# First group of heads of a causal attention: another route for its stacked operands, another order of its maxima, shift rows and V products

## The diff under test

Group 0's stacks are copied from SBUF to SBUF by 18 DMAs of 32 KB each (15 issued by SyncE, 3 by ScalarE); the rows of q and k are reordered in the weights so that its 32 rows lie together. The other 12 heads still go through DRAM, and their transfers are issued after those. Group 0's maxima are 12 banks, six for heads 0 and 1, then six for heads 2 and 3, each with a shift row of its own; the pairs of exact scores are reordered to suit. TensorE issues 15 banks of maxima ahead of the first exact scores instead of 19, and 10 idle matmuls instead of 13. Group 0's four V products follow its last exact scores in one stretch, with a bank of maxima after each. VectorE adds the bias to the first part of q. GpSimd masks the keys of groups 1 to 3, which ScalarE did.

```diff
-THREE_BANKS = 27
+THREE_BANKS = 25
 LATE_PAIR = 14
 SHIFT_TURN = 2
-SHIFT_AFTER = 2
+SHIFT_AFTER = (4, 3, 3)
+FIRST_MAXIMA = ((3, 0, 1), (3, 1, 1), (2, 0, 1), (2, 1, 1), (1, 0, 2), (0, 0, 2),
+                (3, 2, 1), (3, 3, 1), (2, 2, 1), (2, 3, 1), (1, 2, 2), (0, 2, 2))
+FIRST_PAIRS = (0, 2, 1, 3, 4)
 WEIGH_AFTER = ((9, 0), (11, 1), (12, 3), (13, 2))
+FIRST_WEIGH_AFTER = 9
 OUTPUTS_AFTER = 18
+LAST_SHIFT_TURN = 25
...
-WARM_STACKS = (1, 5)
-LEAD = 8
+WARM_STACKS = (1, 3)
+LEAD = 3
...
+        def first_stack(queue, made, stack, i, which, place, row):
+
+            rows = slice((place * PARTS + row) * HD, (place * PARTS + row + 1) * HD)
+            queue.wait_ge(made, i + 1)
+            queue.dma_start(stack[rows, 0:HG], qkp[0:HG * HD, i, which, :]).then_inc(a_spread[0], 16)
+
+        def first_queries(queue, i):
+            for place in range(PARTS):
+                first_stack(queue, a_pq, Q, i, 0, place, i)
+
+        def first_keys(queue, i):
+            for place in range(PARTS):
+                first_stack(queue, a_pk, K, i, 1, place, (i - place) % PARTS)
...
+            for i in range(PARTS):
+                first_queries(sp, i)
+                if i < PARTS - 1:
+                    first_keys(sp, i)
...
-                sp.dma_start(q_dram[i].rearrange("d h s -> (d h) s"), qkp[:, i, 0, :]).then_inc(a_kept[0][i], 16)
+                sp.dma_start(q_dram[i].rearrange("d h s -> (d h) s"), qkp[HG * HD:, i, 0, :]).then_inc(a_kept[0][i], 16)
...
+            def other_keys(g):
+
+                nc.gpsimd.tensor_scalar(k_in_group[:, g, :], qkp[:, 0, 1, :], w["in_group"][:, g:g + 1], None, ALU.mult)\
+                    .then_inc(a_other_keys, 1)
...
+            pool.wait_ge(loaded["p6"], 16)
+            pool.wait_ge(a_pk, 1)
+            for g in range(1, G):
+                other_keys(g)
+            for part, needs in ((1, 2), (0, 3), (2, 4), (3, 5)):
+                drop_later_keys(0, part, needs)
...
-                    act.wait_ge(a_q, 1)
-                nc.scalar.activation(qkp[:, i, 0, :], ps[:, 0, :], ACT.Identity, bias=w["bq"]).then_inc(a_pq, 1)
-                if i:
-                    act.wait_ge(a_rk, i)
...
+            first_keys(act, PARTS - 1)
+
+            def first_shift(n):
+
+                act.wait_ge(a_st, n + 1)
+                nc.scalar.activation(first_shp[:, n, :], ps[0:HG * T // 2, 7, n * P:(n + 1) * P], ACT.Copy, scale=-1.0)\
+                    .then_inc(a_sh, 1)
+                act.wait_ge(a_sh, n + 1)
+                heads = slice(n * HG // 2, (n + 1) * HG // 2)
+                act.dma_start(Q[KQ:KS, heads].rearrange("o h (t s) -> o (h t) s", t=T), first_shp[:, n, :])\
+                    .then_inc(a_first_shifted[n], 16)
+
+            first_shift(0)
...
+            first_shift(1)
...
+            def first_shift_turn(n):
+                pe.wait_ge(a_md, (n + 1) * len(FIRST_MAXIMA) // 2)
+                pe.wait_ge(a_xT, 2)
+                if n:
+                    pe.wait_ge(a_sh, 1)
+                heads = slice(n * HG // 2, (n + 1) * HG // 2)
+                mm(ps[0:HG * T // 2, 7, n * P:(n + 1) * P], mx[:, heads].rearrange("p h t -> p (h t)"), ident[:]).then_inc(a_st, 1)
...
-                    pe.wait_ge(a_spread[g], 16 * 2 * PARTS)
-                    pe.wait_ge(a_shifted[g], 16)
+                    pe.wait_ge(a_spread[g], 16 * 2 * PARTS if g else 16 * 2 * PARTS * PARTS)
+                    if g:
+                        pe.wait_ge(a_shifted[g], 16)
+                    else:
+                        pe.wait_ge(a_first_shifted[0], 16)
+                if n == NEXP // 2 - 1:
+                    pe.wait_ge(a_first_shifted[1], 16)
...
-                pe.wait_ge(a_sel, 4 * g + (1, 3, 4, 3)[key_tile])
+                pe.wait_ge(a_sel, 4 * g + ((1, 3, 4, 3) if g else (2, 3, 4, 3))[key_tile])
+                if key_tile == 0 and g == 0:
+                    pe.wait_ge(a_md, THREE_BANKS)
...
-            next_maxima(NMAX - 2)
-            for n in range(LEAD):
+            next_maxima(6)
+            first_shift_turn(0)
+            for n in range(len(FIRST_MAXIMA) - 8 + LEAD):
                 next_maxima(1)
                 keep_warm(WARM_STACKS[0], 3)
+            first_shift_turn(1)
             keep_warm(WARM_STACKS[1], 3)
             for n in range(G * NEXP + 10):
                 if n < G * NEXP:
                     exp_scores(*divmod(n, NEXP))
                     next_maxima(1)
-                if n == NMAX * (G - 1) - LEAD + 1:
+                if n == LAST_SHIFT_TURN:
                     shift_turn(G - 1)
+                if n == FIRST_WEIGH_AFTER:
+                    next_maxima(1)
+                    for _, key_tile in WEIGH_AFTER:
+                        weigh(0, key_tile)
+                        next_maxima(1)
                 for lag, key_tile in WEIGH_AFTER:
                     g, j = divmod(n - lag, NEXP)
-                    if j == 0 and 0 <= g < G:
+                    if j == 0 and 0 < g < G:
...
+            dve.wait_ge(a_q, 1)
+            nc.vector.tensor_scalar(qkp[:, 0, 0, :], ps[:, 0, :], w["bq"], None, ALU.add).then_inc(a_pq, 1)
+            dve.wait_ge(a_pq, 1)
             queries_in_place(0)
             dve.wait_ge(a_pk, 1)
             nc.vector.tensor_scalar(k_in_group[:, 0, :], qkp[:, 0, 1, :], w["in_group"][:, 0:1], None, ALU.mult)\
                 .then_inc(a_km, 1)
-            for v in range(1, HG):
-                queries_in_place(v)
+            queries_in_place(1)
...
+                    if not g and k == len(FIRST_MAXIMA) // 2:
+                        for v in (2, 3):
+                            queries_in_place(v)
...
+    head = np.concatenate([np.tile(np.arange(HG), HD), np.tile(np.arange(HG, H), HD)])
+    part = np.concatenate([np.repeat(np.arange(HD), HG), np.repeat(np.arange(HD), H - HG)])
```

More of the change, by code:

```diff
@@ L75, with maxima_before, maxima_of, bank_of_maxima @@
 }
-def bank_of_maxima(k):
+def maxima_before(g):
+    return NMAX * g + len(FIRST_MAXIMA) - NMAX if g else 0
+def maxima_of(g):
+    return maxima_before(g + 1) - maxima_before(g)
+def bank_of_maxima(g, k):
+    if not g:
+        return FIRST_MAXIMA[k]
     return (3 - k // HG, k % HG, 1) if k < 2 * HG else (1, 2 * (k - 2 * HG), 2) if k < NMAX - 1 else (0, 0, 4)
@@ L85, in maxima_in, with pair_at @@
     return 4 + n % 3 if n < THREE_BANKS else 4 + n % 2
+def pair_at(g, place):
+    return place if g else FIRST_PAIRS[place]
 def exps_in(pair):
@@ L179, in build @@
         Q, K = sb("Q", [P, H, S], BF16), sb("K", [P, H, S], BF16)
-        q_dram = nc.dram_tensor("q_parts", (PARTS, HD, H, S), BF16).ap()
-        k_dram = nc.dram_tensor("k_parts", (K_PLACES, HD, H, S), BF16).ap()
+        q_dram = nc.dram_tensor("q_parts", (PARTS, HD, H - HG, S), BF16).ap()
+        k_dram = nc.dram_tensor("k_parts", (K_PLACES, HD, H - HG, S), BF16).ap()
         V = sb("V", [P, T, H, VW])
@@ L184, in build @@
         shp = sb("shp", [HG * T, G, P], BF16)
+        first_shp = sb("first_shp", [HG * T // 2, 2, P], BF16)
         probs = sb("probs", [P, 2, NEXP, 512])
@@ L219, in build @@
         a_shifted = [sem(f"a_shifted{g}") for g in range(G)]
+        a_first_shifted = [sem(f"a_first_shifted{n}") for n in range(2)]
         a_mx, a_md, a_st, a_sh, a_sc, a_ex, a_sel = sems("a_mx a_md a_st a_sh a_sc a_ex a_sel")
+        a_other_keys = sem("a_other_keys")
         a_av, a_ot, a_otr, a_on = sems("a_av a_ot a_otr a_on")
@@ L262, in keep_k, with shift @@
                 sp.dma_start(k_dram[i:K_PLACES:PARTS].rearrange("n d h s -> (d h) n s"),
-                             qkp[:, i, 1, :].unsqueeze(1).to_broadcast([P, places, S])).then_inc(a_kept[1][i], 16)
+                             qkp[HG * HD:, i, 1, :].unsqueeze(1).to_broadcast([P - HG * HD, places, S])).then_inc(a_kept[1][i], 16)
             def spread_q(g, i):
-                if g == 0 and i == 0:
+                if g == 1 and i == 0:
                     for j in range(PARTS):
                         sp.wait_ge(a_kept[0][j], 16)
-                heads = slice(g * HG, (g + 1) * HG)
-                sp.dma_start(Q[i * PARTS * HD:(i + 1) * PARTS * HD, heads],
+                heads = slice((g - 1) * HG, g * HG)
+                sp.dma_start(Q[i * PARTS * HD:(i + 1) * PARTS * HD, g * HG:(g + 1) * HG],
                              q_dram[:, :, heads].rearrange("j d h s -> (j d) (h s)")).then_inc(a_spread[g], 16)
             def spread_k(g, i):
-                if g == 0 and i == 0:
+                if g == 1 and i == 0:
                     for j in range(PARTS):
                         sp.wait_ge(a_kept[1][j], 16)
-                heads = slice(g * HG, (g + 1) * HG)
-                sp.dma_start(K[i * PARTS * HD:(i + 1) * PARTS * HD, heads],
+                heads = slice((g - 1) * HG, g * HG)
+                sp.dma_start(K[i * PARTS * HD:(i + 1) * PARTS * HD, g * HG:(g + 1) * HG],
```

(107 more changed lines are left out.)

1 line of the change is left out of this document (removed).

## The program it belongs to

```python
def _L1_attn_ref(x, Wq, bq, Wk, bk, Wv, bv):      # 16 heads of 8 features
    inv_scale = 1.0 / math.sqrt(hd)
    q = jnp.einsum('bse,hde->bshd', x, Wq) + bq
    k = jnp.einsum('bse,hde->bshd', x, Wk) + bk
    v = jnp.einsum('bse,hde->bshd', x, Wv) + bv
    mask = jnp.triu(jnp.full((s, s), -jnp.inf, dtype=x.dtype), k=1)
    scores = (jnp.einsum('bqhd,bkhd->bhqk', q, k) + mask) * inv_scale
    attn = jax.nn.softmax(scores, axis=-1)
    return jnp.einsum('bhqk,bkhd->bqhd', attn, v).reshape(b, s, h * hd)
```

## Where the time went without the edit

| | |
|---|---|
| time, median of 3 | 117.72 us (116.95 to 117.83) |
| profiled execution | 117.9 us, span of its slowest core 116.2 us |
| attention stage | about 40 to 89 us of the span |
| TensorE busy | 101.8 us (88%) |
| VectorE busy | 73.3 us (63%) |
| ScalarE busy | 58.0 us (50%) |
| GpSimd busy | 25.4 us (22%) |
| granted TensorE clock, 40 to 88 us | 1.00 of full speed |

### Profiler output for the unedited kernel

One profiled execution on the slowest core, in us unless ns is written; L12 is line 12 of the kernel. 1 busy time (PEld: TensorE's weight loads), 2 busy tenths in 40 slices (PEclk: granted clock), 3 DMA queues, 4 the chain that ended last, 5 costly groups with the idle time before them and its releaser, 6 DMA issues.

```text
span 116.2 us, 2038 instructions; the slowest of 8 cores (113.7 to 116.2 us)
## 1 busy us (share of the span) xinstructions
PE 101.8 (88%) x724; PEld 55.3 (48%) x724; DVE 73.3 (63%) x241; ACT 58.0 (50%) x110; POOL 25.4 (22%) x68
## 2 busy tenths in 40 slices
PE   5989897979969898996999999989988999999900
PEld 2366544458952552442643453452525356546900
DVE  0623497697988269994896495741317960899180
ACT  3400542666882289200686385577750428245571
POOL 3095002700000710000063135045270025000000
PEclk9999999999999999999999999999999999589995
DMA  2799999997000029367207006100000000000003
GB/s 48 194 308 341 285 345 306 369 344 280 13 0 6 3 99 232 97 152 155 44 1 185 18 1 178 31 0 4 0 0 6 0 0 0 0 0 0 6 0 90
DMA packets 4801, 12.03 MB, mean 104 GB/s; under 512 B 781, under 2 KB 3190, under 8 KB 4535
## 3 DMA queue, kind: packets, MB, share of 16 engines
q1 hardware_dynamic: 4485, 11.76, 34.4%
q10 hardware_dynamic: 306, 0.14, 0.4%
HBM read 10.55 MB, written 1.31 MB: 102 GB/s over the span
## 4 chain that ended last, share of the span: by engine, by line
PE 60%; DVE 19%; ACT 10%; DMA 4%; issue 3%; POOL 1%; SPq 0%; ACTq 0%; DVEq 0%
PE banks L538 55%; DVE mx L1146 8%; DMA p<-in_p 4%; DVE st L916 2%; PE banks L640 2%; DVE prod L968 2%; ACT probs L485 2%; PE banks L804 1%; ACT hid L434 1%; DVE mv L922 1%; ACT wdnT L419 1%; ACT logs L381 1%; PE banks L560 1%; ACT rstd L382 1%; ACT x L532 1%
## 5 line engine op out<-in xcount | busy, mean ns | idle before, releaser
L1146 DVE TENSOR_REDUCE mx<-banks 128x1 f32<-128x512 f32 (+3 forms) x44 | 25.7, 633 | 7.5 <-PE banks L538 7.4
L485 ACT ACTIVATE probs<-banks 128x1024 f32<-128x1024 f32 x20 | 20.1, 1023 | 14.7 <-PE banks L538 14.6
L538 PE MATMUL banks<-idle 128*128 128x512 bf16 x88 | 25.2, 411 | 1.7 <-DVE idle L1036 1.2
L362 POOL TENSOR_SCALAR_AFFINE_SELECT probs<-probs 128x256 f32<-128x256 f32 (+1 forms) x28 | 11.7, 439 | 33.8 <-ACT probs L485 33.6
L538 PE MATMUL banks<-k_in_group,q_in_place 128*128 128x512 bf16 (+3 forms) x64 | 16.4, 302 | 1.0 <-DVE mx L1146 0.6
L538 PE MATMUL banks<-Q,K 73*128 73x384 bf16 (+2 forms) x64 | 14.2, 301 | 1.0 <-issue 1.0
L538 PEld LDWEIGHTS banks<-idle 128*128 128x128 bf16 x88 | 8.6, 104 | 12.1 <-issue 3.2
L538 PE MATMUL banks<-probs,V 128*32 128x512 f32 (+3 forms) x128 | 11.6, 444 | 0.6 <-POOL probs L362 0.6
L538 PE MATMUL banks<-causal,ident 128*128 128x128 bf16 (+1 forms) x52 | 11.6, 230 | 0.0
L538 PE MATMUL banks<-xT,p 128*128 128x256 f32 (+2 forms) x24 | 9.7, 518 | 0.9 <-ACT xT L445 0.8
L538 PEld LDWEIGHTS banks<-Q,K 73*128 73x128 bf16 x64 | 5.2, 97 | 9.7 <-issue 7.9
(11 more groups left out here) (140 smaller groups left out, 145.9 us busy)
## 6 DMA issues: line engine op xcount, KB each, us to landing
TW1T<-in_TW1T SPq DMA_DIRECT2D x1, 2048.0 KB, 18.4
TW2T<-in_TW2T SPq DMA_DIRECT2D x1, 2048.0 KB, 23.6
p<-in_p SPq DMA_DIRECT2D x2, 704.0 KB, 9.7
Q<-q_parts SPq DMA_DIRECT2D x12, 96.0 KB
K<-k_parts SPq DMA_DIRECT2D x12, 96.0 KB
p<-in_p SPq DMA_DIRECT2D x1, 828.0 KB, 12.9
k_parts<-qkp SPq DMA_DIRECT2D x2, 256.0 KB, 3.6
p<-in_p SPq DMA_DIRECT2D x1, 448.0 KB, 6.7
```

What stands on the lines that cost most here:

```text
L362: last = nc.gpsimd.affine_select(out=diagonals, in_=diagonals, pattern=[[0, diagonals.shape[1]], [1, P]], base=0, channel_multiplier=-1, c ...
L485: nc.scalar.activation(probs[:, g % 2, 2 * j:2 * j + 2, :], ps[:, bank:bank + 2, :], ACT.Exp, scale=SCALE)\
L538: return nc.tensor.matmul(o, lhsT, rhs, start=start, stop=stop, **kw)
L1146: nc.vector.tensor_reduce(out=mx[:, first:first + heads, t], in_=scores, op=ALU.max, axis=AX_X)\
```

## On the chip

Run time went up by 4.6%.

The changed kernel took 123.66 us, median of 4 runs (121.83 to 124.25), against 117.44 us before (116.95 to 117.83); the ratio is 1.0462, 95% interval 1.0267 to 1.0657. It is slower by about 5 us. Ratios leave disturbed runs out, and none is given where one run alone is left. The profiled execution of the changed kernel is its fastest, 3.9 us longer than the profiled one before; what the other executions lost beyond that no profile shows.

A forecast was written before the change was run, and what follows sets the result against it. VectorE's maxima were taken to set the pace to about 60 us, then TensorE: 60.16 - 58.2 - 1.1 leaves 0.9 us, 1.2 us gained in all with a short second wait, so 116.5 us, range 114.9 to 118.0 us.

The forecast's parts named there:

- The start of the exact scores: TensorE reaches the first exact scores after 15 banks of maxima, near 51 us instead of 54.96, 4 us earlier.
- The way to the other side that the prediction named: 18 copies keep SyncE's queue busy to about 48 us, later transfers land late, ScalarE idles; TensorE waits 2 us more: 118.6 us.
- VectorE's pace: 25 banks of maxima from 42.9 us take 13.7 us, two query copies 0.6 us, one wait 1 us: done at 58.2 us.
- The banks moved behind the start: TensorE has four more banks of maxima ahead of it once it sets the pace, costing 1.1 us.
- The 1 us for the second shift row: Issued near 50.5 us after 12 banks, taking 3 to 5 us, it makes the fifth bank of scores wait about 1 us.

## Looking back

### Why the prediction was wrong

The prediction was 116.5 us, 1.2 us less than the 117.72 us then on record; measured were 123.66 us against 117.44 us, 4.6% slower. The main cause is one that it never priced: ScalarE scales the shift rows of groups 2 and 3 one pair of exponentials later, after the fourth instead of the third. The changed kernel with that put back went from a ratio of 1.046 (1.027 to 1.066) to 1.018 (1.003 to 1.034). The kernel before with the shift rows of groups 1 to 3 scaled one pair later took 122.47 us, a ratio of 1.034 (1.014 to 1.053); about 0.5 us of that is a wait for group 1's row which the changed kernel does not have.

**The turns of the outputs were left out of the sum.** This is the step that failed. The prediction followed VectorE's maxima, the stacks and the V products, and put everything behind them at no change. But TensorE turns (transposes) the outputs of a group into the PSUM bank from which ScalarE must first have read the next shift row. In the changed kernel ScalarE did a pair of 1.02 us before that reading, and TensorE waited 1.09 us at 79.6 us of the span and 0.39 us at 70.5 us. Early scaling in the changed kernel shortened the interval from first scores to the first turn by 0.56 us and that between the turns by 1.26 us (9.85 to 8.59).

**The idle microsecond had a second price, the clock.** In one profiled execution of each of four kernels with the late scaling (the changed one, two variants of it, and the kernel before with that scaling), the granted clock fell to half behind the 1.09 us wait on 10 of 32 cores (mean of the 4 us behind it 0.57 to 0.71). In those of four kernels with the early scaling (the kernel before and three variants of the changed one), where the wait is absent, no core of 32 fell to half there; two on one die went to 0.81 from 82 to 92 us, with no such wait ahead. The wait alone does not decide it: in one of the four late kernels all eight cores had it and kept 1.00. Where the clock fell, the next interval, between the turns of groups 1 and 2, took 7.36 us instead of 5.77, 1.6 us more, and the time is that of the slowest core. Together this is 0.56 + 1.26 + 1.59 = 3.4 us on the slowest core of the changed kernel, out of 4.8 us lost in the stage. With six of the direct copies issued by ScalarE and the late scaling left, cores with the clock at 1.00 had spans of 116.9 to 117.3 us, but the slowest had 119.6 us.

**The start of the exact scores, forecast 4 us earlier, near 51 us, came at 53.94 us instead of 54.96.** The sum had no term for the issue of the direct copies. The way to the other side that the prediction named had one, but took SyncE's queue as busy to about 48 us; each direct copy took it 0.67 us, against 0.32 us for a copy of a whole part to DRAM before, and it was busy to 52.2 us. On a core where the clock had stayed up TensorE was done with what it had ahead at 52.46 us, itself 1.5 us behind the forecast, and then waited 1.50 us for the last copy. With three more of the copies moved to ScalarE the scores started 1.65 us earlier. That edit, together with the early scaling, gave a ratio of 1.0009 (0.9975 to 1.0044).

**VectorE's pace was taken as unbroken but for 1 us.** The prediction had 25 banks done at 58.2 us; they were done at 60.3 us. Between the two halves of group 0's maxima TensorE had nothing to do, VectorE's two copies of q took 1.04 us instead of the forecast 0.6, and TensorE stood 1.62 us; then VectorE waited again at the start of the scores (2.37 us where the clock had stayed up). The V products began at 60.45 us instead of 60.95, half a microsecond gained where two were forecast.

**The banks moved behind the start were priced at 1.1 us.** The direction was right. In the interval from first scores to first turn, 16.36 us with the early scaling against 14.30 us before, the five banks and the V products in one stretch are 2.06 us: with 20 banks ahead, the products spread as before and the early scaling, two cores were back at 14.30 us. A bank adds 0.22 to 0.33 us between two banks of scores in the timeline, by its form, so five are an estimated 1.1 to 1.7 us; what the stretch adds was not measured. Ahead of the start the banks were not free either: from the projection's end to the first turn that kernel took 29.1 to 29.7 us, against 29.3 to 29.6 us.

**The 1 us for the second shift row was not there.** It was late, issued at 53.61 us where 50.5 was forecast, but so were the scores: the fifth bank of them followed at 56.02 us, with TensorE busy up to 0.1 us before. On a core that issued the row at 52.04 us the fifth bank came no earlier, at 56.05 us. What the row would have cost had the scores begun near 51 us is not shown.

The other way out that the prediction named, late transfers and an idle ScalarE, 118.6 us in all, has its first half in the copies' issue. Whether ScalarE's idle 5 us in the stretch cost anything of their own is not shown: the kernel with the stretch left in, the early scaling and six copies on ScalarE was as fast as before, but on five of its cores the exact scores also started 1.5 to 3.0 us earlier after the projection, and its own five banks and the stretch took about 2 us of that back.

### What to carry to other kernels

Before moving a small operation behind a long one on an engine off the critical path, look for everything on the critical engine that waits for its buffer to come free: here a 0.25 us scaling behind a 1.02 us exponential cost over 3 us of 117 on the slowest core, because a PSUM bank was shared. Price an idle microsecond of TensorE on the slowest core and not on the median one, since the clock may fall behind it. And splitting a transfer into many small ones costs the issuing queue its time for each: count issues times the duration in the queue's rows before counting bytes.

### What the runs showed of the hardware

An idle TensorE of 1.09 us in an otherwise dense stretch was followed by a fall to the lower of the two clock levels, 1.2 instead of 2.4 GHz, on 10 of 32 cores (granted clock 0.50 in single microseconds), and the same kernel on the same chip showed it on some cores and not on others. The page "TensorE: Matmul & The Clock Gate" of the Trainium skill, Part 1, gives these two levels and says that the gate follows how busy the engine has lately been. As to the levels the trace agrees, with 0.50 and 1.00; the V products of one key tile took 1.80 us in a stretch whose mean was 0.71, and 1.06 us at 1.00.

The same fall was seen earlier, at 47 to 50 us, on three cores of the changed kernel, behind the 1.62 us wait for VectorE. There it cost the start of the scores nothing, since they waited for the copies anyway: they started 12.9 us after the projection with it and 13.0 to 13.1 us without. In the kernel with the early scaling one core fell to 0.50 at 56 to 58 us, behind a 1.62 us wait for the direct copies, and reached the first turn 17.75 us after its first scores instead of 16.36.

A granted clock of 0.81 showed on four cores of one die in the profile of that kernel, on two from 51 to 57 us and on two from 82 to 92 us. No run here shows what brought it.

A copy from 32 partitions of SBUF to 8 partitions, 32 KB, kept SyncE's queue for 0.67 us (one for 0.78 us) and ScalarE's for 0.72 to 0.82 us; a copy of 128 partitions to DRAM, 128 KB, kept SyncE's for 0.32 us in the kernel before. Landing took 1.9 to 2.6 us for the copies out of the parts of q and k. The page "DMA: Bandwidth & Descriptors" of the Trainium skill, in its anatomy of one DMA, puts the fixed cost at about 2.0 us for a transfer issued by GpSimd; the landing times here, of transfers issued by SyncE and ScalarE, lie near it. It gives the sequencer's dispatch about 50 ns of that, beside a small and variable generation of descriptors. The queue's rows here show 0.67 us for each copy and do not part the two, and for the issue as a whole the measurement decides.

GpSimd took 1.56 us for each masked copy of the keys (one took 1.65 us), which ScalarE did in 0.72 us in the kernel before. While it ran, one of VectorE's copies of q took 0.78 us instead of 0.35. That the one caused the other was not tried.
